# Two halves of the spectral mode mixing, and a merged seam before layer 0, in a four-layer image kernel

### What does this kernel compute?

```python
# layer 0: two wavelet levels, deepest bands mixed, rebuilt, plus dense
x = x + gelu(inverse(w * bands(_gn(x))) + einsum('bhwi,io->bhwo', _gn(x), dense_kernel) + dense_bias)
# layer 1: lowest 16 x 16 Fourier modes, mixed by complex weights per mode
x_ft = rfft2(transpose(_gn(x), (0, 3, 1, 2)), norm='ortho')
out_modes = einsum('bixy,ioxy->boxy', x_ft[:, :, :16, :16], Wc)
x = x + irfft2(padded(out_modes), norm='ortho')
x = x + codebook[argmin(distance(_gn(x), codebook))]   # layer 2, 512 codes
x = x + conv3x3(_gn(x)) + bias                          # layer 3, by FFT there
```

### What does the change do?

The seam: VectorE lifts eight rows in a step, in a longer `lift` buffer; layer 0 begins at chunk 1 and ends with chunk 0; GpSimd starts on a chunk when its rows are lifted; the barrier between mixing and layer 0 goes. The modes: the fold, the mode vectors, the mixing and the turning are made for two halves of the y modes, the first half's fold inside the image DFT. The loop: on TensorE, ScalarE and VectorE an image is parted in `first` and `second`, and the loop's body is `second(b)` and `first(b + 1)`; GpSimd's interpolation is written out.

```diff
 FAR = 3.0e38
 ENGINES = 5
-PHASES = 6
...
-        lift = SCR[:, 6912:7168].rearrange("p (k c) -> p k c", c=C)
+        lift = SCR[:, 6912:7424].rearrange("p (k c) -> p k c", c=C)
         mbt = [SCR[:, 512 * u:512 * u + 512].rearrange("p (m n) -> p m n", n=P) for u in range(2)]
...
         om = SCR[:, 5632:6144].rearrange("p (y n t) -> p y n t", n=16, t=2)
         om2 = SCR[:, 6144:6656].rearrange("p (y n t) -> p y n t", n=16, t=2)
-        both_dft = SCR[:, 6656:7680]
-        om_low = SCR[:, 6656:7168].rearrange("p (y n t) -> p y n t", n=16, t=2)
+        both_dft = SCR[:, 6656:7168]
+        om_low = SCR[:, 4096:4608].rearrange("p (y n t) -> p y n t", n=16, t=2)
         DV16 = SCR[:, 7168:7680].bitcast(F16).rearrange("p (t n) -> p t n", t=4)
         OT = SCR[0:96, 0:1024].bitcast(F16).rearrange("p (o s y) -> p o s y", s=2, y=MODES)
...
         WM = R1[:, 0:2048].rearrange("p (n o) -> p n o", o=C)
         W16 = R1[:, 4096:6144].bitcast(F16).rearrange("p (n s o) -> p n s o", s=2, o=C)
-        WB = [(R1[:, 2048 * i:2048 * (i + 1)] if i < 4 else SCR[:, 2048 * (i - 4):2048 * (i - 3)]).bitcast(F16).rearrange(
+        WB = [(R1[:, 2048 * (i + 1) % 8192:2048 * (i + 1) % 8192 + 2048] if i < 4 else SCR[:, 2048 * (i - 4):2048 * (i - 3)]).bitcast(F16).rearrange(
             "p (n s o) -> p n s o", s=2, o=C) for i in range(6)]
         ZH, ZL = (R1[:, 2048 * u:2048 * (u + 1)].bitcast(F16).rearrange("p (h o) -> p h o", o=C) for u in range(2))
...
         CHUNKS = 16
         NST = 12
-        LIFTS = 70
+        LIFTS = 43
         HALVES = 32
         AHEAD = HALVES + 4
+
+        def chunk_at(place):
+
+            return (place + 1) * 2048 if not isinstance(place, int) else (place + 1) % CHUNKS * 2048
+
+        LIFTED = [(1, 7, 1, 6)] + [(8 * g, 8, 8 * g - 1, 8) for g in range(1, 7)] + [(56, 4, 55, 4), (60, 4, 59, 4)]
+        LIFT_MIXED = [2 * g + 2 for g in range(7)] + [15, 16]
+
+        def lifts_for(c):
+
+            if c in (0, CHUNKS - 1):
+                return LIFTS
+            last = 4 * c + 4
+            return 4 * (1 + next(i for i, (k, n, _, _) in enumerate(LIFTED) if k <= last < k + n))
...
                     band_fetch(b, i)
-                barrier(sp, b, 1)
                 def fetch(j):
                     i = j % 6
                     sp.dma_start(WB[i].rearrange("p n s o -> p (n s o)"), halves[j]).then_inc(s_wld[i], 16)
                 for j in range(4):
-                    sp.wait_ge(s_si, b * 32 + 8 * j + 8)
+                    sp.wait_ge(s_si, b * 32 + (8 * j + 14 if j < 3 else 32))
                     past(sp)
                     fetch(j)
-                barrier(sp, b, 2)
+                barrier(sp, b, 1)
...
                 turn_bands(0)
                 turn_bands(1)
+                pe.wait_ge(s_folded, 2 * b + 1)
+                past(pe)
+                pe.matmul(bank(7)[:, 2:3], dn[:], nb, start=True, stop=True).then_inc(s_fold, 1)
                 for g in range(16):
...
-                pe.matmul(bank(7)[:, 2:3], dn[:], nb, start=True, stop=True).then_inc(s_fold, 1)
-                barrier(pe, b, 1)
                 def product(n, m, at, first=False):
...
                         if m:
                             row_dft(c, m - 1, u)
                         elif not first:
                             row_dft(c - 1, 3, 1 - u)
                 pe.wait_ge(s_folded, 2 * b + 2)
+                past(pe)
+                pe.wait_ge(s_mo, 2 + b * 16 + 16)
+                past(pe)
                 for m in range(2):
-                    product(b * 64 + m, m, (m * 512, b * 32), True)
+                    product(b * 64 + m, m, (chunk_at(0) + m * 512, b * 32), True)
                 layer0_steps(0, 0, True, False)
                 layer0_steps(1, 1, False, False)
...
                 layer0_steps(CHUNKS - 2, 0, False, False)
                 layer0_steps(CHUNKS - 1, 1, False, True)
                 row_dft(CHUNKS - 1, 3, 1)
-                barrier(pe, b, 2)
-
+                barrier(pe, b, 1)
+
+
+                def fold_sides(half):
+
+                    pe.wait_ge(s_bd, b * 2 + half + 1)
+                    past(pe)
+                    sides = both_dft.rearrange("p (y q n) -> p y q n", q=2, n=32)
+                    for q in range(2):
+                        t = pe.matmul(bank(6)[0:C, 256 * half:256 * half + 256], id32[:, q * C:(q + 1) * C], sides[:, :, q, :],
+                                      start=q == 0, stop=q == 1)
+                    t.then_inc(s_ff, 1)
+
+                def mix_modes(j):
+
+                    i = j % 6
+                    loads = 2 if i < 2 else 1
+                    pe.wait_ge(s_wld[i], (b * loads + j // 6 + 1) * 16)
+                    for md in range(32):
+                        k = j * 32 + md
+                        t = pe.matmul(bank(2 + k // 128)[:, 4 * (k % 128):4 * (k % 128) + 4], WB[i][:, md],
+                                      DV16[:, :, k:k + 1], start=True, stop=True)
+                    t.then_inc(s_om, 1)
+
+                def turn_modes(half):
+
+                    pe.wait_ge(s_oms, b * 6 + 3 * half + 3)
+                    past(pe)
+                    for s, src in enumerate((om, om2)):
+                        for y in range(8 * half, 8 * half + 8):
+                            for k in range(3):
+                                t = pe.matmul(modes_in(s, half)[32 * k:32 * k + 32, :, y % 8], src[:, y, :, :], fld[:],
+                                              start=True, stop=True)
+                    t.then_inc(s_ot, 1)
                 for g in range(9):
                     if g < 8:
...
                         mean(b, 1)
                     if g == 2:
                         variance(b, 1)
+                    if g == 6:
+                        fold_sides(0)
                     pe.wait_ge(s_atc, b * 8 + g + 2)
                     for yy in range(2):
...
                                           start=part == 0, stop=part == 1)
                     t.then_inc(s_fg, 1)
-                pe.wait_ge(s_bd, b * 2 + 2)
+                pe.wait_ge(s_dv, b * 14 + 8)
                 past(pe)
-                sides = both_dft.rearrange("p (y q n) -> p y q n", q=2, n=32)
-                for q in range(2):
-                    t = pe.matmul(bank(2)[0:C, :], id32[:, q * C:(q + 1) * C], sides[:, :, q, :], start=q == 0, stop=q == 1)
...
+                mix_modes(4)
+                mix_modes(5)
+                turn_modes(0)
+                mix_modes(6)
+                mix_modes(7)
+                turn_modes(1)
+                barrier(pe, b, 2)
                 def columns_synthesis(g):
...
                 barrier(pe, b + 1, 0)
+            first(0)
             if B > 1:
                 with pe.Fori(0, B - 1) as b:
-                    image(b, False)
-            image(B - 1, True)
+                    second(b, False)
+                    first(b + 1)
+            second(B - 1, True)
...
                     act.wait_ge(s_mm, n + 1)
                     act.activation(R1[:, ds(at, 512)], bank(2 + u), ACT.Copy).then_inc(s_mo, 1)
+
+                def rows_high(n, u):
+                    act.wait_ge(s_si, n + 1)
+                    act.activation(syn_hi[u], syn, ACT.Copy).then_inc(s_sh, 1)
                 normalise_bands(b * 16, 0)
                 with act.Fori(0, 7) as g:
...
                         normalise_bands(n + 1, 1 - u)
                         store_bands(n, (2 * g + u) * 512, u)
                 normalise_bands(b * 16 + 15, 1)
+                rows_high(b * 32, 0)
                 store_bands(b * 16 + 14, 14 * 512, 0)
+                rows_high(b * 32 + 1, 1)
                 store_bands(b * 16 + 15, 15 * 512, 1)
-                barrier(act, b, 1)
                 def gelu(n, m):
                     act.wait_ge(s_l0, n + 1)
                     act.activation(bank(m), bank(m), ACT.Gelu_apprx_tanh, bias=fb).then_inc(s_g, 1)
...
                 act.wait_ge(s_folded, 2 * b + 2)
-                rows_high(b * 32, 0)
-                rows_high(b * 32 + 1, 1)
...
                     act.activation(aft[g % 2], bank(g % 2).rearrange("p (n m) -> p n m", m=P),
                                    ACT.Copy).then_inc(s_atc, 1)
                     if g == 2:
...
+                        root(b, 1)
+                for half in range(2):
+                    act.wait_ge(s_om, b * 8 + 4 * half + 4)
+                    mixed_low(half)
+                    act.wait_ge(s_oms, b * 6 + 3 * half + 1)
+                    past(act)
+                    part = slice(8 * half, 8 * half + 8)
+                    act.activation(om2[:, part, :, 0], om[:, part, :, 1], ACT.Copy).then_inc(s_oms, 1)
+                    act.activation(om2[:, part, :, 1], om[:, part, :, 0], ACT.Copy, scale=-1.0).then_inc(s_oms, 1)
+                    act.wait_ge(s_ot, b * 2 + half + 1)
+                    past(act)
+                    for s in range(2):
```

(149 more changed lines are left out.)

57 lines of the change are left out of this document (9 added, 48 removed).

### What did one profiled run look like?

One profiled execution on the slowest core, in us unless ns is written; L12 is line 12 of the kernel. 1 busy time (PEld: TensorE's weight loads), 2 busy tenths in 40 slices (PEclk: granted clock), 3 DMA queues, 4 the chain that ended last, 5 costly groups with the idle time before them and its releaser, 6 DMA issues. The chain is left out here.

```text
span 8324.7 us, 211241 instructions
## 1 busy us (share of the span) xinstructions
PE 7559.7 (91%) x65616; PEld 3965.3 (48%) x65616; DVE 7074.5 (85%) x15883; ACT 5798.9 (70%) x10018; POOL 3280.9 (39%) x2964
## 2 busy tenths in 40 slices
PE   3789998899988999899988999899998899988999
PEld 2543455434564345633456334563355533555334
DVE  7779897798878988799877998779987799887984
ACT  3669747796477964689546995479945699456982
POOL 5414454144432444324433344324444244542430
PEclk6889999899999999899998999999999899998999
DMA  7100161002600035100451005410053100630002
GB/s 195 59 27 2 43 165 47 23 2 64 168 25 21 2 85 150 41 2 2 101 134 42 2 2 120 114 42 2 2 141 99 37 2 9 151 85 32 1 6 77
DMA packets 1039425, 483.13 MB, mean 58 GB/s; under 512 B 738944, under 2 KB 1004384, under 8 KB 1028192
## 3 DMA queue, kind: packets, MB, share of 16 engines
q1 hardware_dynamic: 1038432, 470.73, 21.5%
HBM read 295.29 MB, written 175.37 MB: 57 GB/s over the span
## 5 line engine op out<-in xcount | busy, mean ns | idle before, releaser
L774 PE MATMUL PS<-score_hi,R 64*128 64x512 f16 x8192 | 1577.5, 384 | 1.2 <-DVE negsharp L1467 1.1
L1052 ACT ACTIVATE SCR<-SCR,negsharp 128x512 fp8e4<-128x512 f32 x2048 | 1330.4, 711 | 0.0
L1467 DVE CUSTOM_DVE_ANT_0 R<-PS,SCR 128x512 f32<-128x512 f32 x2048 | 1320.5, 685 | 11.6 <-PE PS L774 6.1
L1052 ACT ACTIVATE SCR<-R,negsharp 128x512 fp8e4<-128x512 f32 x2048 | 1329.4, 710 | 0.1
L1467 DVE CUSTOM_DVE_ANT_0 SCR<-PS,SCR 128x512 f32<-128x512 f32 x2048 | 1321.4, 685 | 4.7 <-PE PS L774 3.2
L1615 POOL TENSOR_TENSOR R<-X,tiny 128x1024 f16<-128x1024 f32 x240 | 454.6, 1894 | 2059.6 <-PE PS L774 2059.6
L905 ACT ACTIVATE R<-PS 128x512 f32<-128x512 f32 x512 | 305.7, 597 | 1234.4 <-PE PS L534 1207.3
L500 PE MATMUL PS<-R,conv_hi 128*128 128x512 f16 x3072 | 1016.5, 385 | 47.2 <-POOL R L1566 47.2
L1114 DVE BATCH_NORM_STATS2 bnst<-X 128x6 f32<-128x512 f32 x1280 | 847.5, 686 | 15.3 <-ACT X L868 7.7
L804 PE MATMUL PS<-R,code_hi 128*64 128x512 fp8e4 x4096 | 827.0, 400 | 11.6 <-DVE X L1474 11.1
L774 PEld LDWEIGHTS PS<-score_hi,R 64*128 64x128 f16 x8192 | 397.8, 94 | 863.3 <-DVE negsharp L1467 419.0
(11 more groups left out here) (207 smaller groups left out, 16673.7 us busy)
## 6 DMA issues: line engine op xcount, KB each, us to landing
SCR<-x SPq DMA_DIRECT2D x450, 352.0 KB, 4.5
out<-R SPq DMA_DIRECT2D x256, 512.0 KB, 3.2
R<-mode_halves SPq DMA_DIRECT2D x48, 1024.0 KB, 4.8
row_bands<-SCR SPq DMA_DIRECT2D x120, 256.0 KB, 4.4
R<-row_bands SPq DMA_DIRECT2D x48, 512.0 KB, 6.1
SCR<-mode_halves SPq DMA_DIRECT2D x16, 1024.0 KB, 5.8
R<-x SPq DMA_DIRECT2D x30, 352.0 KB, 4.6
R<-modes SPq DMA_DIRECT2D x8, 1024.0 KB, 8.3
```

The costliest lines, as they stand in the source:

```text
L774: t = pe.matmul(bank(2 * (k % 3) + q), left[c % 2][rows, pix], table[rows, :], start=i == 0, stop=i == 2)
L1052: act.activation(OH[k % 3][t2].bitcast(F8), sharp[(2 * k + t2) % 16], ACT.Exp, bias=negsharp[:, k % 8, t2:t2 + 1], scale=-1.0, saturate=Fa ...
L1467: dve.tensor_tensor_reduce(sharp[(2 * k + t2) % 16], bank(2 * (k % 3) + t2), code_bias, -SHARP, FAR, ALU.add, ALU.min, negsharp[:, k % 8, ...
```

### What were the times without the change?

| | before |
|---|---|
| median of 3 runs | 8317.99 us (8316.83 to 8324.0) |
| profiled execution | 8326.51 us, span 8324.7 us |
| TensorE matmul (PE) busy | 7559.7 us (91%) |
| VectorE (DVE) busy | 7074.5 us (85%) |
| ScalarE (ACT) busy | 5798.9 us (70%) |
| GpSimd (POOL) busy | 3280.9 us (39%) |
| mean granted TensorE clock | 0.935 |

### Did it help?

The edit saved 1.3% of the run time.

The changed kernel takes 8212.62 us (median of four runs, 8202.95 to 8216.72), beside 8320.99 us for the kernel before (median of four). The ratio is 0.9867, with a 95% interval of 0.985 to 0.9884: 1.33% faster, or 111 us with an interval of 97 to 125. The profiled execution took 8213.84 us, with a span of 8212.0 us. TensorE was busy for 7571.7 us (before: 7559.7), VectorE for 7073.5 (7074.5), and ScalarE for 5800.1 (5798.9). The work is nearly the same; what went is waiting.

A forecast was written before the change was run, and what follows sets the result against it. TensorE was taken to bound most of the kernel (91% busy), with waits in chains at two places per image. The terms summed as 8 x (11 + 8) + 7 x 2 = 166 us saved, so 8155 us, range 8115 to 8215.

The forecast's parts named there:

- The step on the seam: Between band mixing and layer 0: eight-row lifting, chunk 1 first and no barrier were to save 11 us per image.
- The step on the modes: Spectral mode stage: folding the first half during the DFT and halving turning and copying, less extra fold, saves 8 us per image.
- Its second term: Modes: only half of turning and copying stays behind the last weight block, saving 3.2 + 1.0 us.
- Its first term: Modes: with the first half folded during the DFT, mixing starts about 5 us earlier, the last block lands about 4 us earlier.
- The step on the loop: Image loop's turn, 4.45 us: the turns move elsewhere and are partly hidden, 2 us for each of seven turns.
- The way to the other side: Moved turns each show 4.45 us on three engines, layer 0's sixty-four steps each lose 0.4 us: about 8400 us; slower 0.03.

### Why the prediction held, and where its sum was too large

The forecast was 8155 us, faster, with 8115 to 8215 as the range. The kernel took 8212.62 us. The direction was right, but the time lies only 2.4 us inside the upper end of the range: the forecast summed to 166 us saved, and 111 us were saved, with an interval of 97 to 125. Two of the sum's three terms were too large and the third does not show in the times, so that the time fell into the range is owed to the range's width.

**The main cause is the merged seam between the band mixing and layer 0.** With the seam alone the kernel took 8241.49 us against 8311.13 us, 69 us less; with the halved modes alone it took 8283.05 us, 28 us less; with seam and modes and the old loop it took 8211.89 us, about as long as the whole change. The larger part of the seam is the eight-row lifting: alone, with the barrier and the old chunk order, it took 8267.88 us against 8308.26 us, 45 us less, as VectorE ended its lifting 5.3 us behind ScalarE's last store of mixed bands and no longer 10.7 us behind it. The rest, about 24 us (69 - 45, each known to some 14 us), is left for the dropped barrier with the new chunk order and GpSimd's earlier start; this rest was not run by itself.

**The step on the seam was right in kind and a little too large.** It said that the first product would come early and that 11 us per image would stay. TensorE's wait ahead of that product fell from 14.56 to 3.58 us, and the product came 11.2 us sooner behind the mixing's start (36.8 in place of 48.0 us); but 8.6 us per image were measured with the seam alone. The step named two causes of loss, a late last store on ScalarE and the lifting tail on VectorE, and only the second counts: with the store put ahead of the second high copy the product came 2.9 us sooner, VectorE's first sum stayed at 42.4 us behind the mixing's start (42.5 in the changed kernel), and the kernel took 8221.55 us, no less than the changed one.

What the step left out is a price of the overlap itself: GpSimd now interpolates beside the lifting's tail, and the same lifting add takes 0.69 us with GpSimd idle, and 1.53 us where a GpSimd operation of 1.24 us has just begun. In each of the eight images six rows of the tail lengthen so, by 3.35 us together, and none does where GpSimd starts behind the lifting (the kernel before, and the eight-row lifting alone). With the store put first the tail ends 8.6 us behind it, which is the 5.3 us of the eight-row lifting alone and these 3.35.

**The step on the modes was over-sized: 8 us per image were forecast, and 3.5 were measured in time with the modes alone (28 / 8), 3.7 where they were added to the seam (8241.49 and 8211.89 us).** The pairs of profiles gave 3.8 to 6.7. Its second term held: from the last mixed block to the column synthesis 11.4 us became 7.4, 4.0 less, where halved turning and copying were put at 4.2. Its first term did not: the mixing of the modes was to start 5 us earlier and end about 4 us earlier. It started 6.5 us earlier (20.6 in place of 27.1 us behind the row DFT's turning) and ended 2.7 us earlier (35.2 in place of 37.9). The waits for weight blocks 6 and 7 went, but in their place stand the wait for the second half's vectors, 2.43 us, and the first half's turning, 3.63 us. The latter costs little there: moved behind the blocks, the blocks were waited for (0.43 and 1.43 us) and the stage grew by 3.8 us. The rest of the shortfall, between the profiles and the times, is open. Before the change the stage takes 45.30 us in an image with a granted clock of 0.69 and 51.70 us in one with 0.53, with the same instructions, so a sum from one image's rows is loose by nearly as much as the term it gave.

**The step on the loop was not borne out.** It put 2 us on each of seven turns, partly hidden at their new places, 14 us in all. With seam and modes kept and the loop turning where it did before, the kernel took 8211.89 us (ratio 0.9876 to the kernel before), the changed one 8212.62 us (0.9867): no gain stands out, though the intervals of these two ratios would admit 14 us. The profiles show the turns paid for elsewhere. Ahead of the band mixing 3.8 us vanished in each of seven images, 26 us in all (the gap of 4.45 us became 0.44). In return TensorE starts 2.5 to 3.2 us after the statistics it needs behind layer 1's rows, in the six images in which its branch is taken, and 0.05 us after them with the loop put back; the seventh branch, which leaves the loop, takes under 0.1 us. From the column synthesis to the code bias an image is 2.9 us longer (64.6 and 61.7 us), and from the band mixing to the row-DFT turning 1.0 us longer (181.4 and 180.4 us), 0.7 of it between VectorE's first and ninth sum: 32 us in all over eight images. Why layer 0's start lengthens stays open. The stage of the modes went the other way (42.6 and 44.3 us), but with the modes alone it took 43.1 us in the old loop, so that is not laid to the loop.

**The way to the other side did not come.** It had the moved turns of three engines exposed and each of layer 0's 64 steps 0.4 us slower, for about 8400 us. Of the three engines' turns only TensorE's has a long branch, and once VectorE had caught up the steps kept their pace: from VectorE's ninth sum to the row DFT's turning they took 121.2 us, as before.

### What carries over to other kernels?

Ahead of a barrier, look for the engine that trails the others in small dependent steps: here twice as many rows per step brought 45 of 69 us, and taking the barrier away could bring only what was left. A first product that starts earlier is worth nothing until the next engine is ready for its result; follow the chain to the first step that runs at the stage's normal pace. When GpSimd is let start beside VectorE's rows, price those rows longer than they are alone: here by 3.35 us per image, out of a gain of 8.6. Moving a loop's turn moved its cost to other waits of the same engine here, and paid nothing that shows.

### What did the runs show of the hardware?

VectorE's operations on two SBUF operands lengthen beside GpSimd's. In the changed kernel's seam the eight-row add takes 0.69 us with GpSimd idle (the rows that start at 1274.61 to 1278.80 us) and 1.53 us from 1280.25 on, where GpSimd runs from 1279.99 to 1281.23; GpSimd's own rows lengthen too.

```profile
1279.99 1.24 POOL L1657 TENSOR_TENSOR SCR<-SCR 128x512 f16<-128x512 f32 x1 [17.82 <-ACT SCR L996]
1280.25 1.53 DVE L1340 TENSOR_TENSOR SCR<-R 128x512 f32<-128x512 f32 x1
1281.41 0.84 POOL L1653 TENSOR_TENSOR SCR<-R 128x256 f32<-128x256 f32 x1 [0.18 <-POOL SCR L1657]
1281.81 0.98 DVE L1344 SCALAR_TENSOR_TENSOR R<-SCR,R 128x512 f32<-128x512 f32 x1
1282.21 1.17 POOL L1654 TENSOR_TENSOR SCR<-R 128x256 f32<-128x256 f32 x1
1282.83 0.83 DVE L1340 TENSOR_TENSOR SCR<-R 128x256 f32<-128x256 f32 x1
...
1284.16 1.39 DVE L1340 TENSOR_TENSOR SCR<-R 128x256 f32<-128x256 f32 x1
...
1285.58 0.85 DVE L1344 SCALAR_TENSOR_TENSOR R<-SCR,R 128x256 f32<-128x256 f32 x1
...
1286.47 0.83 DVE L1340 TENSOR_TENSOR SCR<-R 128x256 f32<-128x256 f32 x1
```

Alone the 128x512 rows take 0.69 us and the 128x256 rows 0.42; the six beside GpSimd (1.53, 0.98, 0.83, 1.39, 0.85 and 0.83) take 6.41 us in place of 3.06.

Where VectorE was idle (the eight-row lifting alone, 1301.99 us) the first of these GpSimd operations took 0.61 us; beside the lifting it took 0.84. The Trainium skill, page "SBUF — State Buffer", section "SBUF: two separate sides", states that VectorE and GpSimd share a port pair as an exclusive lock, which a VectorE operation with two SBUF inputs takes against a GpSimd operation that reads SBUF, and that the loser blocks for the whole of the other instruction. The trace agrees nearly: the add that began 0.26 us into GpSimd's 1.24 us grew by 0.84 us, where 0.98 us of that operation were left.

The image loop's turn shows in the branch of TensorE alone: its six taken branches took 3.4 to 4.1 us each in the changed kernel, while the branches of ScalarE and VectorE there have medians of 45 and 63 ns. The Trainium skill, page "Runtime: NRT & Kernel Launch", section "Instruction fetch mechanics", states that a taken branch whose target lies outside the current window of two pages forces a fetch of the target page by DMA before execution can go on. The trace agrees: in each of the six a packet of 16384 bytes on an instruction queue starts 0.9 to 1.5 us after the branch does, where such packets are otherwise 13 us apart in the median. No run here shows why the other two engines' turns do not show in their branches.
